# Scores of two batches in a row, and x of one batch added by VectorE, in the front of a gated cross-attention block

## The edit

In group 0, TensorE turns q of batch 1 ahead of the scores of batch 0, and the scores of batch 1 follow those of batch 0 and the spreading of the gates; the turning of the expert matrix comes after them. VectorE copies the turned q of batch 1 first, takes both maxima in a row, then makes both `probs`, and only then the lo part of the expert matrix; ScalarE makes the hi part of that matrix after the exponentials of batch 1. For batch 0, `place_x` and `keep_x1` are gone: `attend` alone fills the bank, and VectorE adds it to x in SBUF (`add_attended`), from which the statistics and h are then read. Batch 1 keeps its way through the bank, with `place_x` now ahead of both `attend`.

```diff
@@ -458,17 +458,14 @@
                 if b:
                     pe.wait_ge(tanh_ready, 1)
                 pe.wait_ge(x_loaded[b], 16)
-                mm = pe.matmul(attended_bank(0, b)[:], ident[:], xs[:, b, :], start=b == 1, stop=b == 0)
-                if b == 0:
-                    mm.then_inc(attended, 1)
+                pe.matmul(attended_bank(0, b)[:], ident[:], xs[:, b, :], start=True, stop=False)
 
             def attend(n, b):
                 if is_first(n):
 
                     pe.wait_ge(probs_ready, nth(n, b))
-                    mm = pe.matmul(attended_bank(n, b)[:], probs[:, b, :], ctx[:, b, :], start=b == 0, stop=b == 1)
-                    if b:
-                        mm.then_inc(attended, 1)
+                    pe.matmul(attended_bank(n, b)[:], probs[:, b, :], ctx[:, b, :], start=b == 0, stop=True
+                              ).then_inc(attended, 1)
                     return
                 pe.wait_ge(probs_lo_ready, nth_split(n, b))
                 pe.wait_ge(v_lo_ready, nth_split(n, b))
@@ -644,14 +641,13 @@
             transpose_ctx(0, 0)
             transpose_q(0, 0)
             transpose_ctx(0, 1)
+            transpose_q(0, 1)
             scores(0, 0)
             spread_gates()
-            transpose_q(0, 1)
+            scores(0, 1)
             transpose_expert()
-            scores(0, 1)
+            place_x(1)
             attend(0, 0)
-            place_x(0)
-            place_x(1)
             attend(0, 1)
             expert_fc2(0)
             transpose_h(0, 0)
@@ -844,9 +840,9 @@
             act.wait_ge(gates_spread, 1)
             act.activation(gates[:], lat_bank[:, 0:2], ACT.Tanh).then_inc(tanh_ready, 1)
             exponentials(0, 0)
-            expertT_hi_part()
             split_hi_half("fc2", 0)
             exponentials(0, 1)
+            expertT_hi_part()
             split_hi_half("fc2", 1)
             split_hi("up0")
             split_hi("up1")
@@ -854,7 +850,6 @@
             hT_hi_part(0, 0)
             for a in range(2):
                 hT_hi_half(a)
-            keep_x1(0)
             keep_x1(1)
             out_w_hi_part(0)
             out_w_hi_part(1)
@@ -917,7 +912,9 @@
 
             def qT_part(n, b):
                 dve.wait_ge(qT_made, nth(n, b))
-                if not is_first(n):
+                if is_first(n):
+                    dve.wait_ge(qT_ready, nth(n, b) - 1)
+                else:
                     dve.wait_ge(scores_made, nth(n, b) - PAIR)
                 dve.tensor_copy(flat(qT, b), turned_q_bank(n, b)[:]).then_inc(qT_ready, 1)
 
@@ -956,7 +953,7 @@
                                          ).then_inc(probs_lo_ready, 1)
 
             def x1_whole(n, b):
-                return attended_bank(n, b)[:] if is_first(n) else xs[:, PAIR * n + b, :]
+                return attended_bank(n, b)[:] if is_first(n) and b else xs[:, PAIR * n + b, :]
 
             def add_attended(n, b):
                 at = xs[:, PAIR * n + b, :]
@@ -964,7 +961,7 @@
                 dve.tensor_tensor(at, at, attended_bank(n, b)[:], ALU.add).then_inc(x1_ready, 1)
 
             def x1_stats(n, b):
-                if is_first(n):
+                if is_first(n) and b:
                     wait_apart(dve, attended, nth(n, b))
                 else:
                     wait_apart(dve, x1_ready, nth(n, b))
@@ -1082,12 +1079,13 @@
             dve.memset(ones_row[:], 1.0).then_inc(ones_ready, 1)
             make_q(0, 0)
             make_q(0, 1)
+            qT_part(0, 1)
             score_max(0, 0)
-            qT_part(0, 1)
+            score_max(0, 1)
             whole_probs(0)
-            score_max(0, 1)
+            whole_probs(1)
             expertT_lo_part()
-            whole_probs(1)
+            add_attended(0, 0)
             x1_stats(0, 0)
             x1_stats(0, 1)
             make_h(0, 0)
```

## The program it belongs to

```
q = layernorm5(x)
sim = einsum('ncs,nds->ncd', ctx, q) * 128 ** -0.5
sim = softmax(sim, axis=1)                           # over ctx's tokens, for each token of q
x = x + tanh(g_xattn) * einsum('ncd,nds->ncs', sim, ctx)
h = layernorm5(x)
routing = sum(top2(h @ gate_w))                      # 8 experts' logits
shared = relu(h @ up_w) ** 2 @ down_w                # 512 -> 1024 -> 512
routed = (h @ fc1_w @ expert_w) * routing @ fc2_w    # 512 -> 256 -> 256 -> 512
out = x + tanh(g_ffn) * layernorm(shared + routed, gamma, beta)
```

## The kernel as it stood

| what | before |
|---|---|
| time, median of 3 runs | 158.37 us (158.25 to 158.38) |
| time of the profiled execution | 158.09 us |
| its span in the trace | 156.3 us |
| PE (TensorE) busy | 148.7 us, 95% |
| DVE (VectorE) busy | 88.8 us, 57% |
| ACT (ScalarE) busy | 67.4 us, 43% |
| POOL (GpSimd) busy | 56.8 us, 36% |
| chain that ended last | PE 91%, DVE 4%, DMA 2% |
| granted TensorE clock | 0.995 |

### One profiled run, no edit

One profiled execution on the slowest core, in us unless ns is written; L12 is line 12 of the kernel. 1 busy time (PEld: TensorE's weight loads), 2 busy tenths in 40 slices (PEclk: granted clock), 3 DMA queues, 4 the chain that ended last, 5 costly groups with the idle time before them and its releaser, 6 DMA issues.

```text
span 156.3 us, 2880 instructions
## 1 busy us (share of the span) xinstructions
PE 148.7 (95%) x984; PEld 134.1 (86%) x984; DVE 88.8 (57%) x217; ACT 67.4 (43%) x128; POOL 56.8 (36%) x67
## 2 busy tenths in 40 slices
PE   7999899999999999999999999999999999999970
PEld 7664699999888899998888999998888999988960
DVE  1667786558677576137777675156877521231624
ACT  3458699975603058573002067753011066430000
POOL 1236999999549216300144108100144100000101
PEclk9999999999999999999999999999999999999998
DMA  5999998933000123500000110000000210000102
GB/s 146 305 338 362 346 382 273 141 94 111 2 0 0 71 72 92 173 4 0 2 0 0 67 67 0 0 0 0 0 0 0 71 67 0 0 0 4 65 2 67
DMA packets 9230, 13.00 MB, mean 83 GB/s; under 512 B 1156, under 2 KB 4740, under 8 KB 9220
## 3 DMA queue, kind: packets, MB, share of 16 engines
q1 hardware_dynamic: 8692, 12.34, 24.0%
q0 software_dynamic: 528, 0.52, 2.3%
HBM read 10.24 MB, written 2.10 MB: 79 GB/s over the span
## 4 chain that ended last, share of the span: by engine, by line
PE 91%; DVE 4%; DMA 2%; issue 1%; ACT 0%; DVEq 0%
PE down_bank L408 12%; PE down_bank L406 12%; PE down_bank L407 12%; PE up_bank L408 7%; PE up_bank L407 7%; PE up_bank L406 7%; PE down_bank L447 5%; PE lat_bank L406 4%; PE lat_bank L407 4%; PE lat_bank L408 4%; PE tok_bank L413 3%; PE ctx_bank L413 3%; DMA xs<-in_x_dram 2%; PE ctx_bank L408 1%; PE ctx_bank L406 1%; PE ctx_bank L407 1%
## 5 line engine op out<-in xcount | busy, mean ns | idle before, releaser
L406 PE MATMUL down_bank<-down_hi,act_hi 128*128 128x512 f32 (+1 forms) x72 | 27.9, 388 | 0.0
L406 PE MATMUL up_bank<-hT_hi,up_hi 128*128 128x256 f32 x96 | 27.6, 288 | 0.0
L408 PE MATMUL up_bank<-hT_hi,up_lo 128*128 128x256 f32 x96 | 27.1, 283 | 0.0
L407 PE MATMUL up_bank<-hT_lo,up_hi 128*128 128x256 f32 x96 | 27.1, 283 | 0.0
L408 PE MATMUL down_bank<-down_hi,act_lo 128*128 128x512 f32 (+1 forms) x72 | 26.6, 369 | 0.0
L407 PE MATMUL down_bank<-down_lo,act_hi 128*128 128x512 f32 (+1 forms) x72 | 26.4, 367 | 0.0
L1153 POOL TENSOR_TENSOR rstd_x<-rstd_x,neg_half 128x1 f32<-128x1 f32 x16 | 9.8, 635 | 40.0 <-DVE rstd_x L896 35.0
L1153 POOL TENSOR_TENSOR rstd_y<-rstd_y,neg_half 128x1 f32<-128x1 f32 x8 | 4.4, 548 | 42.8 <-DVE rstd_y L896 36.4
L406 PEld LDWEIGHTS up_bank<-hT_hi,up_hi 128*128 128x128 f32 x96 | 18.3, 191 | 0.2
L407 PEld LDWEIGHTS up_bank<-hT_lo,up_hi 128*128 128x128 f32 x96 | 18.4, 191 | 0.1
L408 PEld LDWEIGHTS up_bank<-hT_hi,up_lo 128*128 128x128 f32 x96 | 18.4, 191 | 0.0
(11 more groups left out here) (161 smaller groups left out, 345.1 us busy)
## 6 DMA issues: line engine op xcount, KB each, us to landing
xs<-in_x_dram SPq DMA_DIRECT2D x8, 256.0 KB, 3.8
ctx<-in_ctx_dram SPq DMA_DIRECT2D x8, 256.0 KB, 2.9
raw<-in_L_ffn_up_w_dram SPq DMA_DIRECT2D x4, 512.0 KB, 8.2
raw<-in_L_ffn_down_w_dram SPq DMA_DIRECT2D x4, 512.0 KB, 6.1
out_dram<-xs SPq DMA_DIRECT2D x7, 256.0 KB, 2.0
raw<-in_L_ffn_fc_w_dram SPq DMA_DIRECT2D x2, 512.0 KB, 7.5
fc_lo<-raw POOLq DMA_DIRECT2D x1, 512.0 KB, 5.5
raw_expert<-in_L_ffn_expert_w_dram SPq DMA_DIRECT2D x1, 256.0 KB, 3.9
```

Of the source, the lines that this page charges most:

```text
L406: pe.matmul(to, a_hi, b_hi, start=begins, stop=False)
L407: pe.matmul(to, a_hi, b_lo, start=False, stop=False)
L408: mm = pe.matmul(to, a_lo, b_hi, start=False, stop=ends)
```

## Expected

TensorE was taken as nearly gapless from about 10 us, so VectorE's queue, through h of both batches, set the time. Terms -0.75 + 0.61 + 0.61 + 0.14 - 0.51 gave +0.10 us; forecast 158.5 us, range 158.0 to 159.1.

## Measured

Change in run time: +0.3%.

| what | before | after |
|---|---|---|
| median of 22 runs each | 158.36 us | 158.84 us |
| lowest and highest | 158.05 to 160.21 us | 158.05 to 159.48 us |
| ratio, with its 95% interval | | 1.003 (1.0017 to 1.0044) |
| profiled execution, its span | 158.09 us, 156.3 us | 159.33 us, 157.5 us |
| PE busy | 148.7 us, 95% | 148.6 us, 94% |

What follows compares the result with a forecast made beforehand.

Steps and rivals of the forecast that it cites:

- what the change gives: Front, batch 1: q's copy runs under batch 0's scores, so scores, maximum and probs come about 0.75 us earlier.
- The lo part of the expert matrix and the addition: VectorE's queue behind probs of batch 1: each takes 0.69 us, some 0.61 from start to start when full.
- the wait for the sum: VectorE: the statistics wait 0.14 us for the added x, as the timeline has it for group 1.
- the wait for TensorE that vanishes: VectorE, before the statistics of batch 1: its wait of 0.51 us was to disappear.
- The work taken from TensorE: One placing of x, 0.86 us, leaves TensorE and becomes idle time ahead of the turn of h.
- h of batch 1 was to come 0.1 us later with its root: VectorE's h of batch 1 waits for its own root, some 0.1 us later, though h of batch 0 is faster.
- the strongest way to be slower: SBUF-to-SBUF h meets a GpSimd split, holding up h or root of batch 1: some 0.5 us more, 159.0 us.
- the likely case: Whole kernel: 158.5 us, no change that matters, h of batch 1 some 0.1 us later; within 0.2% had chance 0.50.
- the forecast of +0.1 us: Sum up to h of batch 0: -0.75 + 0.61 + 0.61 + 0.14 - 0.51 = +0.10 us.

## Looking back

### Why the prediction came out as it did

The forecast was 158.5 us, in effect no change, with 158.0 to 159.1 as the range. Measured were 158.84 us against 158.36, a ratio of 1.003 (1.0017 to 1.0044): inside the range, but a small loss and not a draw. The step that failed is the one on what the change gives: 0.75 us in every execution, whatever the loads do.

The main cause. The changed order puts the turn of q of batch 1 ahead of the scores of batch 0, so that both scores wait for x of batch 1. That load is the third to be issued and lands at different times: 3.5 us after its issue in the profiled execution of the kernel before, 4.6 in that of the changed kernel. Issued 1.1 us later in both kernels, it left the kernel before at 158.36 us and moved the changed kernel to 160.52 (four runs, 159.10 to 161.66). With q of batch 1 again turned and copied behind the scores of batch 0, and the turn of the expert matrix again ahead of the scores of batch 1, while the addition stayed on VectorE, the changed kernel took 159.15 us with the loads as they were and 159.24 with the late one.

The traces give the two sides of the sum. From the start of the scores of batch 1 to TensorE's first product behind the turning of h it is 7.88 us before the change (9.52 to 17.40) and 8.89 after (9.80 to 18.69). That cost of 1.0 us hardly depends on the loads: the kernel before takes 7.92 us with the late load and 7.88 with all loads waited for, and in four more traces with x of batch 0 added by VectorE in SBUF (the late load, all loads waited for, the turn put back, the turn put back with the late load) the stretch is 8.88 or 8.89 us. What the change gives is only the earlier start of the scores of batch 1, and that hangs on x: they began 0.84 us earlier in an execution with an early landing (3.3 us after issue, in the kernel with the new order and x of batch 0 still added by TensorE), and 0.28 us later in the profiled execution of the change. So the whole comes to some +0.2 us with an early landing (an estimate put together from two kernels) and to 1.3 us in the profiled one. The fastest runs of the two kernels are both 158.05 us, and the median is 0.48 us up.

Point by point:

- The scores, maximum and `probs` of batch 1 were to come 0.75 us earlier, because the copy of q no longer stands between its turn and its scores. This failed as a constant. In an execution with an early landing they began 0.84 us earlier (8.68 us for 9.52, in the kernel with the new order and x of batch 0 still added by TensorE); in the profiled execution of the change they began 0.28 us later (9.80), since VectorE's statistics waited 1.29 us for x. Part of that lateness came from ctx of batch 1, which landed 4.8 us after its issue and which both orders turn ahead of the scores; the rest is the new order's. Even with the early landing TensorE waited 0.42 us for q of batch 1 ahead of its turn. I had taken the trace of one execution, in which VectorE went from batch 0 to batch 1 without a wait, as if the load always allowed it. In that trace q of batch 1 was ready at 6.84 us and turned at 8.08, a margin of 1.2 us that the change uses up.
- The lo part of the expert matrix and the addition were to cost 0.61 us each and the wait for the sum 0.14, less 0.51 for the wait for TensorE that vanishes: 0.85 in all, from `probs` of batch 1 to h of batch 0. Right in the main: 12.07 to 15.41 us is 3.34 before, 12.36 to 16.43 is 4.07 after, 0.73 more. The wait for TensorE did vanish. But the forecast stopped its sum at h of batch 0, and TensorE goes on only with h of batch 1: from `probs` of batch 1 to that it is 4.07 us before (12.07 to 16.14) and 5.07 after (12.36 to 17.43), 1.00 more.
- The work taken from TensorE was to turn into idle time. Right, in more places than the one named: TensorE still waits 0.67 us for h of batch 0, and stands idle 0.65 us ahead of the product of the expert matrix and 0.34 us ahead of the first half of h of batch 1. Given back to TensorE in the new order, the placing of x brought no gain either: the bank of batch 0 was complete only after the placing that began at 11.95 us, VectorE waited 0.88 us for it, and with the scores of batch 1 0.84 us earlier the span was 156.3 us, as before. So the cost behind the scores is not that of the addition on VectorE alone; in this order either engine's way of adding x takes up what the earlier scores give.
- h of batch 1 was to come 0.1 us later with its root, and if h from SBUF met GpSimd, 0.5 us more. The collision was named as the strongest way to be slower and priced too high, while the likely case left it out. It happens in every trace in which h of batch 0 is read from SBUF: GpSimd's root of batch 1 takes 0.79 us, and 0.55 or 0.56 wherever h is read from PSUM. It costs 0.24 us (3.33 for 3.09 us from the statistics of batch 0 to h of batch 1 when the sum was left in PSUM), and is paid whether the loads are late or not. The Trainium skill, SBUF — State Buffer, section "SBUF: two separate sides", says that VectorE in one of its two-port modes and GpSimd share one pair of ports, which whichever starts first holds for its whole instruction while the other waits. The trace of the change fits that in kind only: the root began with 0.38 us of the h of 0.55 still to run (16.60 to 16.98 us) and grew by 0.24.
- That order and sum cancel when the loads are in time is what the forecast of +0.1 us said. The early landing bears it out roughly, at +0.2 us as worked out above. With both kernels held until all loads had landed, it was 14.86 us from the first statistics to the product behind h before the change and 14.92 after, but with part of either stretch at the granted clock of 0.50 (the level of 1.2 GHz). The forecast did not consider the landings at all, so it is luck that they moved the median by so little that it stayed inside the range.

What stays open: why the landing varies, and how much of the scatter comes from landings, of x or of ctx, and how much from TensorE's pace in the front, which also varied. No execution of the changed kernel near 158.05 us was profiled, so that its x landed early is inferred. With all loads waited for, the changed kernel was the faster one, 162.01 us for 162.77 in four runs of each; that is not explained.

### What to carry to other kernels

Before a step is moved ahead in an in-order queue, look for the load behind it, and ask how much margin it had: a trace is one execution, and a margin of 1.2 us that is spent shows up as scatter and a higher median, with the fastest run unchanged. Compare the spread of the times and not the medians alone, and delay the suspected load in both kernels: that told in one pair of runs what the profiles could only suggest. Work taken from the engine that is nearly always busy is worth nothing where that engine then waits for the engine that took it over.

### What the runs showed of the hardware that was not expected

- Of the loads of 256 KB those issued first and second landed 2.5 to 3.4 us after their issue, the third and fourth 3.3 to 5.3 us after theirs, and they differ with the same load order too: x of batch 1, issued third, landed 3.3 to 4.6 us after its issue in six traces. With ctx of batch 0 made third, that one landed late (5.2 and 4.2 us, in two executions slower than their medians). The Trainium skill, DMA: Bandwidth & Descriptors, section "Latency and other measured facts", gives HBM access as 0.2 us on average and 2 us at high load; no run here shows whether that makes any part of the 1.3 us between the earliest and the latest of the six.
- TensorE's pace in the front varies: with x of batch 1 loaded ahead of ctx of batch 0, four transposes took 1.06 us and the scores of batch 0 1.92, for 0.66 and 1.06 in the changed kernel, while the granted clock of that stretch is recorded as 1.00, the level of 2.4 GHz. TensorE had idled 2.54 us for a load before. But the first two groups of four transposes took 1.07 and 1.12 us in the changed kernel itself, and 1.08 and 1.09 in the kernel before with the late load, with no idle time ahead of them and the clock again recorded as 1.00. And in the changed kernel with the late load TensorE idled 2.87 us and the turn after it took 0.66. In the kernels that waited for all loads the record did show a lower clock, 0.50, after idle times of 1.6 to 2.0 and 1.0 us. What sets the pace is not shown.
- An addition on VectorE with one operand in PSUM takes 0.68 or 0.69 us whether it writes to SBUF or to PSUM.
